# Two attentions of sixteen heads: TensorE's and ScalarE's loops over head pairs written out

## The chip, the cores and the metric

One NeuronCore of a Trainium2 chip runs the whole kernel in one launch; all inputs and the output lie in HBM. The metric is the device time of one execution in microseconds, as the median of several. One execution was also profiled, and every number that is not one of those times is read from that profile. The core's engines are TensorE (PE; its weight loads stand apart as PEld), VectorE (DVE), ScalarE (ACT), GpSimd (POOL) and SyncE (SP), which issues most of the DMAs here. A small "q" behind an engine's name (SPq) means its sequencer, the part that waits, branches and issues.

## The reference

Four sequences of 1024 tokens with 128 features run through four blocks: a causal attention of 16 heads of 8, a mixture of experts, a second attention (not causal), and a three-step feed-forward stage with low-rank corrections. Each block's input is normalised, and its output normalised again and added.

```python
x = x + _layernorm(_L0_attn_ref(_layernorm(x), Wq, Wk, Wv, Wo))        # causal, 16 heads of 8
x = x + _layernorm(_L0_ffn_ref(_layernorm(x), ...))                    # 16 experts, best 2, and a shared one
x = x + _layernorm(_L1_attn_ref(_layernorm(x), W_qkv, b_qkv, W_out, b_out))
x = x + _layernorm(_L1_ffn_ref(_layernorm(x), ...))
# in both attentions, for each of 4 x 16 = 64 heads:
logits = einsum('bhqd,bhkd->bhqk', q, k) * Dh ** -0.5                  # 1024 x 1024 a head
attn = exp(logits - max(logits)) / sum(exp(logits - max(logits)))
out = einsum('bhqk,bhkd->bhqd', attn, v)
```

## The kernel before

Every engine has its own program, and semaphores order them. Outside the attentions the work runs in two rounds of 16 tiles of 128 tokens. Inside an attention the unit is a pair of heads: there are PAIRS = 32 of them, and RING = 4 sets of buffers (Qop, Kop, Vop), so that pair p uses set p % 4.

For each pair and each of eight tiles of 128 keys, TensorE does three things that are interleaved by hand (`side_by_side`, `weigh`). `scores` (L1131) multiplies keys by queries, with the negated row maximum as three more rows of the product, so that the scores come out with the maximum already taken off. `maxima` (L1099) makes the scores of a later pair, two ahead (for the first units three ahead), the other way round, for VectorE to find their row maxima. `weigh` (L1153) multiplies the exponentials by the values. `masked` (L1080) adds the causal mask on diagonal tiles, in the first attention alone.

ScalarE takes the exponential of each block of scores (`weights`, L677), copies the maxima that TensorE has turned (`maxima_copy`, L665) and evicts a pair's context (L697, one for each pair, so that its times mark the pairs). VectorE reduces the maxima (L898). GpSimd splits them into three bf16 parts and stages the values. SP, in one order written out by hand, moves for each pair the turned maxima into rows of the next pair's Qop (`load_maxima`, L413, two transfers), loads Q and K of the pair four ahead (`load_pair`, L402 and L404, twelve transfers, once the scores that used the set are done) and stores the context (L443, four transfers, once it is evicted). TensorE waits for the maxima's rows (`mrow_ready`) ahead of the next pair's first scores.

On each engine the first 28 pairs are a hardware loop over seven groups of four pairs, with the semaphore values worked out in registers from the loop's counter. On TensorE, ScalarE and SP the last four pairs are written out after the loop, since the work that runs ahead ends there. TensorE's loop is closed by a branch on L1203, ScalarE's by one on L702. VectorE's, GpSimd's and SP's loops (L908, L582, L448) have bodies of their own. `attention` and `attention_exp` are called twice, for at1 (causal) and at2.

Of the kernel before, what the change touches and what calls it, by code (L numbers as in the profile page):

```python
# [34 lines left out]
PAIRS = B * H // 2  # L35
RING = 4
# [28 lines left out]
def stack_kernel(nc, A, out):  # L65
    ctx = ExitStack()
    with ctx:
# [552 lines left out]
        def _(act):  # L620
# [40 lines left out]
            def attention_exp(act, at):  # L661
                def maxima_copy(n, s):

                    act.wait_ge(at.mT_ready.handle, at.mT_ready.at(n, 1))
                    act.activation(mst[s][:], at.bank[None][0:2 * 3 * TB, 0:P], ACT.Copy)\  # L665
                        .then_inc(at.mT_copied.handle, 1)

                def weights(p, kt, i, e):

                    a, pars = at.steps[kt][i]  # L670
                    width = at.width[kt][0]
                    c = sum(width[:pars[0]])
                    n = sum(width[par] for par in pars)
                    act.wait_ge(at.t_ready.handle, at.t_ready.at(p, e + 1))
                    if i == 0:
                        act.wait_ge(at.pv_done.handle, at.pv_done.at(p, kt + 1 - 4))
                    act.activation(by_head(Pr[kt % 4])[:, a, c:c + n], at.bank[e][:, 0:n], ACT.Exp)\  # L677
                        .then_inc(at.exp_done.handle, 1)

                def pair(it, u, last):  # L680

                    p = it * RING + u
                    e = 0
                    for kt, blocks in enumerate(at.steps):
                        for i in range(len(blocks)):
                            if e >= 2:
                                weights(p, kt, i, e)
                            e += 1
                        if kt == TURN and not last:
                            maxima_copy(p + 1, (u + 1) % 2)  # L690
                    if not last:
                        weights(p + 1, 0, 0, 0)
                        weights(p + 1, 0, 1, 1)
                    act.wait_ge(at.pv_done.handle, at.pv_done.at(p, TB))
                    s = at.ctx_stored[u % 2]
                    act.wait_ge(s.handle, s.at(it * 2 + u // 2, 0))
                    act.activation(cst[u % 2][:], pv, ACT.Copy).then_inc(at.ctx_evac.handle, 1)  # L697

                maxima_copy(0, 0)
                weights(0, 0, 0, 0)  # L700
                weights(0, 0, 1, 1)
                with act.Fori(0, PAIRS // RING - 1) as it:  # L702
                    for u in range(RING):
                        pair(it, u, False)
                for u in range(RING):
                    pair(PAIRS // RING - 1, u, u == RING - 1)


            act.wait_ge(const_made.handle, 1)
# [18 lines left out]
            act.activation(fWT[:, 4:6, :], bank[7][:, 0:2 * P], ACT.Copy).then_inc(ffn_t_copied.handle, 1)  # L728
            act.activation(bias_mean[:], bank[7][:, 2 * P:2 * P + NB], ACT.Copy).then_inc(ffn_t_copied.handle, 1)
            attention_exp(act, at1)  # L730

            with act.Fori(0, ROUNDS) as it:
# [25 lines left out]
                for u in range(CH):  # L758
                    act.wait_ge(s_proj.handle, s_proj.at(it, u + 1))
                    o = 0 if u % 2 == 0 else 3  # L760
                    for side, s, b in ((0, SCALE, bq_scaled[:]), (1, 1.0, bqkv[:, 1:2])):
                        act.activation(qk[:, side, cols(u)], bank[o + side], ACT.Identity, scale=s, bias=b)
                        last = act.activation(parts[:, 0, side, cols(u)], bank[o + side], ACT.Identity, scale=s, bias=b)
                    last.then_inc(s_first.handle, 1)
            attention_exp(act, at2)

            with act.Fori(0, ROUNDS) as it:
# [276 lines left out]
        def _(pe):  # L1044
# [28 lines left out]
            def attention(at, beside={}):  # L1073
# [31 lines left out]
                def turn_maxima(n, s, before=None):  # L1105
                    pe.wait_ge(at.m_split.handle, at.m_split.at(n, 4))
                    if before is not None:
                        pe.wait_ge(at.exp_done.handle, before)
                    pe.matmul(at.bank[None][0:2 * 3 * TB, 0:P], mp[s][:].rearrange("p a j t -> p (a j t)"), identb[:],
                              start=True, stop=True)\  # L1110
                        .then_inc(at.mT_ready.handle, 1)
# [25 lines left out]
                def weigh(p, u, kt, half):  # L1137

                    if half == 0:
                        pe.wait_ge(at.exp_done.handle, at.exp_done.at(p, sum(map(len, at.steps[:kt + 1]))))  # L1140
                        if kt == 0:
                            pe.wait_ge(at.v_staged.handle, at.v_staged.at(p, 1))
                            pe.wait_ge(at.ctx_evac.handle, at.ctx_evac.at(p, 0))
                    n, j0 = at.width[kt]
                    for par in range(2):
                        lo, hi = max(j0[par], 2 * half), 2 * half + 2
                        if lo >= hi:
                            continue
                        stop = kt + 1 == TB or at.width[kt + 1][1][par] >= hi
                        for a in range(2):  # L1150
                            k = 2 * par + a
                            c = par * n[0] + (lo - j0[par]) * P
                            last = pe.matmul(pv[32 * k:32 * k + 32, lo * P:hi * P], Vop[u][:, kt, a, :],  # L1153
                                             by_head(Pr[kt % 4])[:, a, c:c + (hi - lo) * P], start=kt == 0 and half == 0,
                                             stop=stop, tile_position=(0, 32 * k), skip_group_check=True)
                    if half:
                        last.then_inc(at.pv_done.handle, 1)

                def side_by_side(p, u, kt, a, ahead, last_pair=False):

                    for half in range(2):
                        scores(p, u, kt, 1 - a, half, last_pair)
                        if ahead is not None:
                            maxima(*ahead, kt, a, half)

                def pair(it, u, ahead, ahead_next, last):

                    p = it * RING + u
                    later = lambda n: (it + (u + n) // RING, (u + n) % RING)
                    second = later(2) if ahead else None  # L1170
                    third = later(3) if ahead_next else None
                    for kt in range(TB):
                        if kt:
                            side_by_side(p, u, kt, 0, second, last)
                            weigh(p, u, kt - 1, 0)
                        side_by_side(p, u, kt, 1, second, last)
                        if kt:
                            weigh(p, u, kt - 1, 1)
                        if kt == TURN and not last:
                            turn_maxima(p + 1, (u + 1) % 2, at.exp_done.at(p, at.before[None] + 1))  # L1180
                    if third is not None:
                        s = at.loaded[third[1]]
                        pe.wait_ge(s.handle, s.at(third[0], 16 * LOADS))
                    if not last:
                        pe.wait_ge(at.mrow_ready.handle, at.mrow_ready.at(p + 1, 32))
                        side_by_side(p + 1, (u + 1) % RING, 0, 0, third)
                    weigh(p, u, TB - 1, 0)
                    weigh(p, u, TB - 1, 1)
# [11 lines left out]
                pe.wait_ge(at.loaded[2].handle, at.loaded[2].at(0, 16 * LOADS))  # L1200
                pe.wait_ge(at.mrow_ready.handle, at.mrow_ready.at(0, 32))
                side_by_side(0, 0, 0, 0, (0, 2))
                with pe.Fori(0, PAIRS // RING - 1) as it:  # L1203
                    for u in range(RING):
                        pair(it, u, True, True, False)
                for u in range(RING):
                    pair(PAIRS // RING - 1, u, u < 2, u < 1, u == RING - 1)


            with pe.Fori(0, ROUNDS) as it:  # L1210
# [29 lines left out]
            def banks_read():  # L1240
                pe.wait_ge(ffn_t_copied.handle, 5)

            pe.wait_ge(a_evac.handle, a_evac.at(ROUNDS, 0))
            attention(at1, {(0, TB - 1): turn_low_rank, (1, 1): lambda: merge_low_rank(0),
                            (1, 3): lambda: merge_low_rank(1), (1, TB - 1): banks_read})

# [73 lines left out]
            pe.wait_ge(s_first.handle, s_first.at(ROUNDS, 0))  # L1320
            pe.wait_ge(s_v.handle, s_v.at(ROUNDS, 0))
            attention(at2)

            with pe.Fori(0, ROUNDS) as it:
# [79 lines left out]
```

## Time and profile before

| | us |
|---|---|
| median of 3 runs | 1912.02 |
| lowest and highest of them | 1910.8, 1917.06 |
| the profiled execution | 1917.38 |
| its span, first to last instruction | 1915.8 |

| stage | from, to (us) | length | clock |
|---|---|---|---|
| start, projections | 0 to 81 | 81 | 0.87 |
| first attention | 81 to 640 | 559 | 0.87 |
| middle, two rounds | 640 to 1034 | 394 | 0.83 |
| second attention | 1034 to 1716 | 682 | 0.93 |
| last stage, two rounds | 1716 to 1915.8 | 200 | 0.78 |

The stages are cut by eye at the windows that the profile was asked for. The clock is the mean share of TensorE's 2.4 GHz that was granted in a stretch; single records are 1.0 or 0.5 (2.4 or 1.2 GHz). In a row of 40 slices a digit is the busy share of a slice in tenths, 9 being 90% or more. A row of the windows gives the stretch, its length, the busy time of each engine with its count of instructions, then the clock, the busy share of the DMA engines and GB/s. A row of the timeline gives start, length, engine, line, operation, what is written from what, shapes, count, and in brackets the idle time before it and what ended it. A row of waits gives who waited for whom, the total, how often and the longest. "Issue" is idle time for which the profile names no releaser.

### The profile page before, as it was taken

What the parts mean: (1) busy time and instruction counts of PE and PEld (TensorE: products, weight loads), DVE (VectorE), ACT (ScalarE), POOL (GpSimd) and SP (SyncE); (2) the same over time, 40 slices, a digit from 0 to 9 for tenths busy, and PEclk for the clock granted to TensorE, in tenths of its full rate; (3) what the DMA queues carried; (4) which work ended last, traced back from release to release, by engine and by line L of the source; (5) the groups of instructions that cost most, each with busy time, mean ns of one, the idle gap of its engine ahead of it and who ended that gap; (6) DMA issues with size and microseconds to landing.
All of it is one profiled execution on the core that took longest, in us unless ns stands there. A gap on an engine that the chain in (4) does not pass through costs nothing.

```text
span 1915.8 us, 43755 instructions
## 1 busy us (share of the span) xinstructions
PE 1555.1 (81%) x14368; PEld 640.0 (33%) x14376; DVE 1344.5 (70%) x1884; ACT 1162.8 (61%) x2355; POOL 170.5 (9%) x416
## 2 busy tenths in 40 slices
PE   3588988898999489747975699999999999975655
PEld 2344444444444244334432122222222222213332
DVE  3656767676674344664456798999989989907776
ACT  4346767676676232243223398898988989973444
POOL 4300000000010000020001000000000000000000
PEclk9669989899897679977996699999999999997878
DMA  4421111111110300032003111111101101021000
GB/s 109 144 46 35 33 33 32 35 30 34 28 39 11 92 1 1 1 47 54 0 0 45 23 30 25 29 27 24 32 25 30 26 24 32 15 51 45 10 12 22
DMA packets 104540, 63.63 MB, mean 33 GB/s; under 512 B 69600, under 2 KB 85168, under 8 KB 104336
## 3 DMA queue, kind: packets, MB, share of 16 engines
q1 hardware_dynamic: 100976, 57.46, 12.6%
q8 instruction: 141, 2.31, 0.5%
q0 software_dynamic: 1616, 1.89, 0.4%
q10 hardware_dynamic: 1744, 1.45, 0.3%
q14 instruction: 63, 0.52, 0.1%
HBM read 40.03 MB, written 19.92 MB: 31 GB/s over the span
## 4 chain that ended last, share of the span: by engine, by line
PE 62%; DVE 13%; SPq 9%; issue 7%; ACT 5%; DMA 3%; ACTq 1%; DVEq 0%; POOL 0%; POOLq 0%
PE bank L1153 21%; PE bank L1131 18%; PE bank L1280 3%; PE wide L1266 3%; SPq L443 3%; PE bank L1266 3%; SPq L404 3%; DVE negm L898 3%; PE wide L1099 2%; ACT Pr L677 2%; SPq L402 2%; DVE st L815 2%; DVE qk L881 2%; PE wide L1046 2%; DMA Qop<-mst 1%
## 5 line engine op out<-in xcount | busy, mean ns | idle before, releaser
L898 DVE TENSOR_REDUCE negm<-wide 128x1 f32<-128x1024 f32 (+3 forms) x896 | 952.7, 1104 | 201.5 <-PE wide L1080 145.6
L677 ACT ACTIVATE Pr<-bank 128x512 f32<-128x512 f32 (+3 forms) x1792 | 883.3, 552 | 219.3 <-PE bank L1080 106.4
L1131 PE MATMUL bank<-Qop,Kop 51*128 51x512 bf16 (+3 forms) x1984 | 572.7, 357 | 71.8 <-issue 44.1
L1099 PE MATMUL wide<-Kop,Qop 48*128 48x512 bf16 (+3 forms) x1792 | 553.9, 386 | 49.1 <-DVE negm L898 40.9
L1153 PE MATMUL bank<-Pr,Vop 128*32 128x256 f32 (+1 forms) x6912 | 563.5, 390 | 6.7 <-ACT Pr L677 4.5
L1131 PEld LDWEIGHTS bank<-Qop,Kop 51*128 51x128 bf16 x1984 | 146.6, 95 | 426.2 <-ACT Pr L677 312.1
L1153 PEld LDWEIGHTS bank<-Pr,Vop 128*32 128x32 f32 x6912 | 146.5, 110 | 245.5 <-issue 129.2
L1099 PEld LDWEIGHTS wide<-Kop,Qop 48*128 48x128 bf16 x1792 | 126.6, 95 | 106.3 <-DVE negm L898 80.9
L1046 PE MATMUL wide<-ident,xn 128*128 128x128 f32 x128 | 30.3, 422 | 107.7 <-DVE xn L833 107.7
L1080 PE MATMUL bank<-masks,identb 64*128 64x128 bf16 (+1 forms) x512 | 105.6, 214 | 0.0
L1080 PE MATMUL wide<-masks,identb 64*128 64x128 bf16 (+1 forms) x512 | 105.2, 214 | 0.0
L1080 PE MATMUL bank<-masks,identx 64*128 64x64 bf16 (+1 forms) x512 | 103.2, 209 | 0.0
L1080 PE MATMUL wide<-masks,identx 64*128 64x64 bf16 (+1 forms) x512 | 102.6, 209 | 0.0
L534 POOL COPY Vop<-Vs 128x128 f32 (+1 forms) x64 | 18.2, 291 | 913.2 <-ACT cst L697 913.1
L642 ACT ACTIVATE sd<-var,eps_col 128x16 f32<-128x16 f32 x16 | 4.9, 308 | 138.4 <-DVE var L825 138.4
L904 DVE RECIPROCAL rec<-den 128x64 f32<-128x64 f32 x16 | 8.7, 543 | 100.5 <-DMA den<-ctxT 100.5
L745 ACT ACTIVATE Pr<-wide 128x512 f32<-128x512 f32 (+1 forms) x36 | 21.5, 597 | 85.0 <-PE wide L1268 63.0
L745 ACT ACTIVATE Pr<-bank 128x512 f32<-128x512 f32 (+1 forms) x36 | 21.5, 597 | 83.9 <-PE wide L1268 66.0
L593 POOL TENSOR_TENSOR x<-x,yl 128x512 f32<-128x512 f32 x16 | 26.2, 1635 | 478.5 <-ACT yl L646 477.7
L1280 PE MATMUL bank<-Pr,wd 128*128 128x512 f32 x128 | 66.2, 599 | 2.5 <-DVE Pr L1005 2.5
L1070 PE MATMUL wide<-WT,Pr 128*128 128x128 f32 x128 | 23.3, 366 | 50.4 <-DVE Pr L927 50.4
L1046 PEld LDWEIGHTS wide<-ident,xn 128*128 128x128 f32 x128 | 24.9, 221 | 112.0 <-DVE xn L833 112.0
(212 smaller groups left out, 1590.8 us busy)
## 6 DMA issues: line engine op xcount, KB each, us to landing
ctxT<-cst SPq DMA_DIRECT2D x256, 18.0 KB
scr_0q<-parts SPq DMA_DIRECT2D x4, 768.0 KB, 4.0
scr_0k<-parts SPq DMA_DIRECT2D x4, 768.0 KB, 5.3
Qop<-scr_0q SPq DMA_DIRECT2D x64, 48.0 KB
Kop<-scr_0k SPq DMA_DIRECT2D x64, 48.0 KB
scr_1q<-parts SPq DMA_DIRECT2D x64, 48.0 KB, 2.3
scr_1k<-parts SPq DMA_DIRECT2D x64, 48.0 KB, 2.3
Qop<-scr_1q SPq DMA_DIRECT2D x64, 48.0 KB
```

Source lines behind the costliest of these rows:

```text
L404: sp.dma_start(Kop[u][r:r + DH * n, :], k.unsqueeze(1).to_broadcast([DH, n, T]))\
L443: sp.dma_start(dst, cst[u % 2][32 * k:32 * k + DH + 1, :].rearrange("r (j i) -> r j i", i=P))\
L677: act.activation(by_head(Pr[kt % 4])[:, a, c:c + n], at.bank[e][:, 0:n], ACT.Exp)\
L745: act.activation(sil[n % 2][0:rows, :], bank[3 * (n % 2)][0:rows, :], ACT.Silu).then_inc(e_sil.handle, 1)
L898: dve.tensor_reduce(negm[u % 2][:, heads[0]:heads[-1] + 1, qt], src, AX.X, ALU.max, negate=True)\
L1046: return pe.transpose(dst, src, ident[:])
L1080: last = pe.matmul(out[:, c], eye[rows, :], masks[rows, kind, s, c], start=False, stop=s == 1)
L1099: last = pe.matmul(w[:, 0:m], Qop[u][rows, tok(qt)], Kop[u][rows, c:c + m], start=True, stop=not diag)
L1131: last = pe.matmul(at.bank[e][:, c:c + n[par]], Kop[u][rows, tok(kt)], q, start=True, stop=not diag)
L1153: last = pe.matmul(pv[32 * k:32 * k + 32, lo * P:hi * P], Vop[u][:, kt, a, :], by_head(Pr[kt % 4])[:, a, c:c + (hi - lo) * P], start=kt == ...
L1266: pe.matmul(bank[o + i], w[:, 2 * q - 2:2 * q, :].rearrange("d e i -> d (e i)"), xT[:, cols(u)], start=True, stop=True)
L1280: pe.matmul(bank[6], wd[:, q - 1, :] if q else swd[:], h2[n % 2][0:rows, :], start=q == 0, stop=q == EP).then_inc(e_down.handle, 1)
```

## The change

TensorE's and ScalarE's loops over seven groups, with the written-out group behind them, become one list of all 32 pairs that is laid out when the program is built. Both attentions are made by the same two functions, so four loops go: two on TensorE, two on ScalarE. With the pair's number known at build time, each wait has a constant value and needs no register. The order of the work of each engine is the same; the programs of the other engines are the same.

```diff
@@ -699,11 +699,8 @@
                 maxima_copy(0, 0)
                 weights(0, 0, 0, 0)
                 weights(0, 0, 1, 1)
-                with act.Fori(0, PAIRS // RING - 1) as it:
-                    for u in range(RING):
-                        pair(it, u, False)
-                for u in range(RING):
-                    pair(PAIRS // RING - 1, u, u == RING - 1)
+                for p in range(PAIRS):
+                    pair(p // RING, p % RING, p == PAIRS - 1)
@@ -1200,11 +1197,8 @@
                 side_by_side(0, 0, 0, 0, (0, 2))
-                with pe.Fori(0, PAIRS // RING - 1) as it:
-                    for u in range(RING):
-                        pair(it, u, True, True, False)
-                for u in range(RING):
-                    pair(PAIRS // RING - 1, u, u < 2, u < 1, u == RING - 1)
+                for p in range(PAIRS):
+                    pair(p // RING, p % RING, p + 2 < PAIRS, p + 3 < PAIRS, p == PAIRS - 1)
```

`pair(it, u, ...)` on either engine makes all work of pair it * RING + u; TensorE's arguments say whether the maxima of the pair two ahead and three ahead are made along with it, and whether it is the last.

## Rows read from the trace of the kernel before

**Rows 1.** The page: span, busy time of each engine, slices of TensorE and clock.
```profile
span 1915.8 us, 43755 instructions
...
PE 1555.1 (81%) x14368; PEld 640.0 (33%) x14376; DVE 1344.5 (70%) x1884; ACT 1162.8 (61%) x2355; POOL 170.5 (9%) x416
...
PE   3588988898999489747975699999999999975655
...
PEclk9669989899897679977996699999999999997878
```

**Rows 2.** The page: chain that ended last, shares of the span by engine.
```profile
PE 62%; DVE 13%; SPq 9%; issue 7%; ACT 5%; DMA 3%; ACTq 1%; DVEq 0%; POOL 0%; POOLq 0%
```

**Rows 3.** Windows from the eviction of pair 0 to pair 28's, first and second attention.
```profile
137.56:585.68 448.12, 405.92 (x5800) 205.12 (x5797) 321.67 (x343) 314.05 (x729) 39.52 (x157) 0.93 0.13 33
1105.45:1657.09 551.64, 523.33 (x5406) 140.01 (x5404) 516.79 (x455) 494.97 (x953) 39.13 (x156) 0.97 0.11 27
```

**Rows 4.** Lines L1203 and L702, their branches: ns shortest/median/longest, first and last start.
```profile
L1203 PEldq COMPARE_BRANCH  x14: 83/3632/4027, 182.0 to 1637.6; - x14
...
L702 ACTq COMPARE_BRANCH  x14: 40/45/50, 183.2 to 1638.7; - x14
```

**Rows 5.** Timeline at a boundary of the second attention, TensorE, then ScalarE.
```profile
1160.13 1.07 PE L1153 MATMUL bank<-Pr,Vop 128*32 128x256 f32 x16
1164.44 0.38 PE L1131 MATMUL bank<-Qop,Kop 51*128 51x512 bf16 x1 [3.24 <-issue]
...
1164.86 0.60 ACT L677 ACTIVATE Pr<-bank 128x512 f32<-128x512 f32 x1 [3.00 <-PE bank L1131]
```

**Rows 6.** TensorE's waits, 126 to 520 us, then 1100 to 1640 us.
```profile
PE bank L1131 <- issue: 19.2, 6, 3.5
...
PE bank L1131 <- issue: 17.3, 6, 3.2
```

**Rows 7.** Windows of single pairs of the second attention, cut at evictions.
```profile
1105.45:1124.03 18.58, 18.07 (x195) 4.92 (x193) 18.30 (x17) 17.62 (x35) 1.13 (x5) 1.00 0.11 27
1124.03:1142.69 18.66, 18.26 (x195) 4.94 (x193) 18.46 (x17) 17.62 (x34) 1.09 (x5) 1.00 0.12 28
...
1161.27:1185.62 24.35, 21.13 (x195) 5.42 (x197) 18.65 (x17) 17.84 (x34) 1.12 (x5) 0.86 0.09 23
1638.59:1657.09 18.50, 18.17 (x195) 4.78 (x193) 18.35 (x17) 17.90 (x35) 2.21 (x9) 1.00 0.10 26
```

**Rows 8.** TensorE's waits, 1640 to 1712 us.
```profile
PE bank L1131 <- ACT Pr L677: 1.8, 4, 0.7
```

**Rows 9.** Windows of four pairs of the first attention, cut at evictions.
```profile
459.90:526.56 66.66, 60.34 (x832) 29.79 (x829) 46.03 (x50) 45.03 (x106) 5.61 (x22) 0.90 0.13 32
526.56:585.68 59.12, 55.12 (x832) 28.26 (x829) 45.89 (x50) 44.44 (x105) 7.02 (x27) 1.00 0.14 35
```

**Rows 10.** Timeline of SP, 551 to 568 us, then of TensorE at 569 us.
```profile
554.25 0.32 SPq L402 DMA_DIRECT2D Qop<-scr_0q  x1
...
562.39 4.06 SPq L443 DMA_DIRECT2D ctxT<-cst  x4
...
569.44 0.38 PE L1131 MATMUL bank<-Qop,Kop 51*128 51x512 bf16 x1 [0.94 <-DMA Qop<-mst]
```

**Rows 11.** Windows of TensorE behind a wait for the maxima.
```profile
343.50:352.50 9.00, 8.72 (x74) 0.63 0.18 49
...
540.00:549.00 9.00, 8.52 (x113) 1.00 0.19 51
```

**Rows 12.** Windows of single pairs of the first attention, cut at evictions.
```profile
345.22:361.98 16.76, 16.63 (x211) 7.84 (x208) 11.47 (x13) 11.31 (x27) 1.64 (x6) 0.80 0.11 27
...
541.69:555.85 14.16, 13.81 (x212) 7.07 (x208) 11.46 (x13) 11.13 (x28) 1.65 (x6) 1.00 0.13 32
```

**Rows 13.** The page: the DMA queue that fetches instructions for TensorE: packets, MB.
```profile
q8 instruction: 141, 2.31, 0.5%
```

## What the trace of the kernel before says of the change

> **What bounds the kernel now.** I read the page first, for the stages: two attentions (from about 81 to 640 us and from 1034 to 1716 us) hold TensorE near nine tenths busy, and the row of granted clocks is not full inside them [rows 1]. The chain that ended last is 62% TensorE, and 7% of the span is "issue", time for which the profile names no releaser [rows 2]. So I looked for where that issue time lies. The windows cut at the evictions of the context (L697, one for each pair of heads) hold 448.1 us for pairs 1 to 28 of the first attention and 551.6 us for those of the second [rows 3]; these are the stretches in which both loops run. The branch that closes TensorE's loop (L1203) takes 83 ns when it is not taken, and the median of the 14 is 3.6 us; ScalarE's own (L702) shows 40 to 50 ns, but ScalarE does nothing for 3.00 us behind it in the second attention [rows 4, 5]. TensorE's timeline there is the picture to keep: 16 context matmuls from 1160.13, then 3.24 us of nothing, then scores at 1164.44 [rows 5]. Six such waits in each attention are 19.2 and 17.3 us, all put down to "issue" [rows 6]. Each loop runs seven times, so it branches back six times: the count fits.
>
> A stop of TensorE costs more than its own length. The pair at a boundary of the second attention takes 24.35 us at a mean granted clock of 0.86, its neighbours 18.66 at 1.00 [rows 7]: 5.7 us dearer, of which 3.2 is the stop and the rest is work done at 1.2 GHz until the clock is back at 2.4 GHz.
>
> The best witness is already in the kernel: the last four pairs of each attention are written out, on both engines, with constant waits. Nothing there waits for issue on TensorE: the longest stop of the second attention's is 0.7 us, for ScalarE [rows 8]. That group is what the change makes of all eight.
>
> **Second attention.** Pair 28, which is written out and does the same as a pair in the loop, takes 18.50 us from eviction to eviction [rows 7]. It is a pair in which ScalarE is busy for 17.90, TensorE for 18.17 and VectorE for 18.35, so nothing underneath the branch will let it go much faster, and nothing holds it slower. 28 x 18.50 = 518.0 against 551.6: **33.6 us less**. Six boundaries give about 31 of it, the rest is the step from 18.58 to 18.66 us of a loop's pair to 18.50, as registers are no longer added up for each wait. If VectorE, whose loop stays, holds the pairs at the loop's mean of about 18.6, 2.8 us of this are not had.
>
> **First attention.** Here the last wait is another one. The four pairs from 526.56 to 585.68 cross no branch that is taken and run at clock 1.00: 59.12 us, against 66.66 for the group before with its boundary [rows 9]. 7 x 59.12 = 413.8 against 448.1: **34.3 us less**, if the clock stays up.
>
> What is late next is the row of maxima. SP starts on a pair's twelve loads at 554.25, its four stores run from 562.39 to 566.45, then come the two transfers of the maxima, and TensorE's next scores start at 569.44 after 0.94 us of waiting for them [rows 10]. SP starts when the scores of a pair are done, and its 14 us of issuing and the landing end after the next pair's work; so TensorE waits once in two pairs, behind every odd one. The 59.12 us hold two such waits already. But half of them lie now at the boundaries, where the branch covers them: after the change there are 14 in the stretch that stand alone.
>
> Their price is the clock, and the trace answers both ways. Seven waits stand alone now, one in each iteration, behind the second pair. After four of them the next 9 us ran at 1.00; after three of them at 0.62 or 0.63, though the waits look alike [rows 11] (one row of each kind stands). A pair that begins with a fall of the clock takes 16.76 us, one without 14.16 [rows 12]: 2.6 us each. Three in seven of 14 is 6 falls, 15.6 us given back. The ends are none (0 us) and all 14 (36.4 us); I take 15.6, from the nearest rows there are. **First attention: 34.3 - 15.6 = 18.7 us less.**
>
> **What costs nothing.** Order of work, tiles, transfers and waits stay, on every engine; no wait is added and no queue is passed. What TensorE and ScalarE execute is what they executed, less the register work and the branches. The programs grow in memory, but TensorE fetches its program as it runs already now: 141 packets and 2.31 MB [rows 13]. The rest of the kernel (start, middle stage, last stage, pairs 29 to 31, and the first pair with its wait for the first maxima) is not touched.
>
> **Sum.** 33.6 + 18.7 = 52.3 us. The profiled execution took 1917.4 us, 1.6 more than its span of 1915.8; by it, 1865. It was 5.4 us over the median of the three runs, 1912.0, and slower than all three, which I read as one in which the clock fell more often than usual. From the median I take the same 52.3: **1860 us**.
>
> **The rivals.**
> 1. *The first attention gives all of it back.* Every wait for the maxima is followed by the lower clock: 36.4 us against 34.3. Then only the second attention gains: 1912 - 33.6 + 2.1 = 1880 us. For it: three of seven. Against it: the last group of the first attention ran through with no fall, and four of seven waits had none. Chance 0.14 for 1874 and above.
> 2. *Nothing to measure.* The 3 us behind a branch were not fetching but a wait that the profile doesn't name, and the same wait stands in the written-out program, or the program is laid out as it was. Only the branch instruction itself is saved: at most 0.1 us (83 ns not taken) for each of 12, some 1 us: 1911 us. Against it: the seventh time the branch falls through, the same pair follows, and no stop comes (83 ns, and 18.50 us for the pair). Chance 0.03. On this the Trainium skill has a price too: "Advanced Engine Details and Errata", section Control Flow Timing, puts a compare-and-branch at about 108 ns; by that alone 12 would give 1.3 us, and the time would be about this rival's. The trace does not agree for taken branches of this loop: its median is 3.6 us.
> 3. *Slower: straight-line fetching does not keep up.* If programs that are never run twice make TensorE stop at each new piece of its program, the price is a stop for each packet of the attentions. They hold about nine tenths of the matmuls, so some 126 of 141 packets; at the 2.9 us of a usual boundary stop that is 365 us, 2277 in all; it decides from 52.3 / 126 = 0.4 us a packet. For it: it is the same fetching that stops the branch. Against it: a group is already about ten packets long, so that an iteration fetches its body anew, and in the written-out group of the second attention no stop is longer than 0.7 us [rows 8]. Chance 0.04.
>
> **How the numbers follow.** Forecast with its own spread (1844 to 1874): 0.76; rival 1: 0.14; rival 2: 0.03; rival 3: 0.04; the remaining 0.03 is a faster end, where the half-clock pairs 30 and 31 of the first attention begin at another phase and stay at full clock. The range runs from no fall at all (1912 - 67.9 = 1844) to all 14 falls with the second attention at 18.6 us (1880 + 2.8 = 1883). Faster by over 0.3%, which is about what a measurement of this kernel can tell from no change: 0.93; within: 0.03; slower: 0.04.
>
> **What would show it.** In the profile after, L1203 and L702 should have no branches; evictions of the second attention should be 18.5 us apart from pair 1 to pair 31, with clock 1.00 throughout, and "issue" waits over 2 us inside the loops' stretches should be gone on both engines. In the first attention four pairs should take 59 us where the clock holds and 62 to 65 where it falls once or twice, with the waits for the maxima, about 1 us each, behind odd pairs. The prediction is wrong if stops appear about every 16 KB of TensorE's program, if VectorE or ScalarE makes the second attention's pairs longer than 18.6, or if the waits for the maxima grow.

## The result, and the profile after

The changed kernel takes 1850.26 us (median of 4 runs, 1846.18 to 1863.59), the kernel before 1914.54 beside it (4 runs, 1910.8 to 1918.87): 0.9676 of the time, 95% interval 0.962 to 0.9731. The profiled execution took 1852.77 us, its span is 1851.2. Measured again later on another occasion, the ratio was 0.9692 (0.9625 to 0.976).

The page of the kernel after, to be held against [rows 1, 2, 13]: span, busy times, slices of TensorE and its clock, the queue that fetches instructions for TensorE, and the chain's shares.

```profile
span 1851.2 us, 39594 instructions
...
PE 1527.2 (82%) x14376; PEld 626.8 (34%) x14376; DVE 1341.8 (72%) x1884; ACT 1165.7 (63%) x2355; POOL 170.7 (9%) x416
...
PE   3489999999999389648966699999999999965655
...
PEclk9669999999996689867986599999999999987878
...
q8 instruction: 107, 1.75, 0.4%
...
PE 71%; DVE 13%; ACT 7%; issue 5%; DMA 1%; ACTq 0%; SPq 0%; DVEq 0%; POOL 0%; POOLq 0%
```

The engines do the same work (the counts of activations and VectorE instructions agree, those of matmuls but for 8 that the trace before lacks); 4161 instructions fewer are on record, those of registers, branches and waits. The clock's row shows 9s through pairs 1 to 28 of both attentions, 139 to 555 us and 1064 to 1620 us. SP has left the chain, from 9% to 0%; that does not say that nobody waits for it, since the waits for its maxima now count as issue (below). TensorE fetches 34 packets of 16 KB less, which fits a program that no longer goes back for its body. The experiments below show whose saving it is: 107 packets with TensorE's pairs alone written out (e1_pe_only), 141 with ScalarE's alone (e2_act_only), 122 with two branches back for each attention (e3_body8).

Windows of the kernel after, cut as [rows 3, 7, 9]: both stretches from pair 0 to pair 28, one pair of the second attention (its fourth, where a boundary was), then one group of four pairs of the first.

```profile
138.18:549.97 411.79, 385.40 (x5800) 196.82 (x5797) 320.49 (x343) 310.51 (x730) 39.58 (x157) 0.99 0.14 36
1071.70:1589.70 518.00, 508.75 (x5406) 133.86 (x5404) 514.71 (x455) 501.32 (x953) 39.15 (x156) 1.00 0.11 28
...
1127.20:1145.70 18.50, 18.17 (x195) 4.78 (x193) 18.35 (x17) 17.91 (x35) 1.12 (x5) 1.00 0.10 27
...
199.02:257.62 58.60, 54.47 (x832) 27.94 (x829) 45.85 (x50) 44.31 (x106) 5.70 (x22) 1.00 0.14 36
```

The second attention went from 551.64 to 518.00 us, the first from 448.12 to 411.79. TensorE's waits say why, first in the first attention (126 to 580 us), then in the second (1072 to 1590 us):

```profile
PE bank L1128 <- issue: 18.8, 25, 1.3
...
PE bank L1128 <- ACT Pr L677: 5.1, 22, 0.3
```

In the second attention no wait for issue is left, and the longest of any kind is 0.3 us, against six of 17.3 us in all [rows 6]. In the first there are 25, against six and 14 for the maxima before, but none over 1.3 us. They are no fetching: the wait for the maxima now has a constant, and the profile finds no releaser for it and calls it issue. The timeline of SP and of TensorE at one of them shows what it is, and behind it the line of SP that goes with TensorE's at 569.44 in [rows 10]:

```profile
267.62 1.63 SPq L413 DMA_DIRECT2D Qop<-mst  x2
...
270.60 0.37 PE L1128 MATMUL bank<-Qop,Kop 51*128 51x512 bf16 x1 [0.56 <-issue]
```

```profile
566.50 1.60 SPq L413 DMA_DIRECT2D Qop<-mst  x2
```

SP has issued the maxima's second transfer at 269.25, and 1.35 us later TensorE goes on; before it was 1.34 (568.10 to 569.44), and there the profile named the transfer as the releaser.

The stages that the change does not touch moved too. The kernel before, then after: from the first attention's last eviction to the second's first, and from the second's last to the end.

```profile
639.62:1105.45 465.83, 333.15 (x1298) 152.56 (x1307) 265.96 (x626) 133.96 (x256) 34.12 (x30) 0.80 0.15 27
1712.42:1915.80 203.38, 110.76 (x368) 63.69 (x368) 134.60 (x303) 82.21 (x137) 14.01 (x10) 0.78 0.11 29
```

```profile
603.38:1071.70 468.32, 336.34 (x1304) 151.44 (x1306) 266.08 (x626) 134.23 (x257) 34.14 (x30) 0.79 0.15 27
1645.03:1851.20 206.17, 114.92 (x368) 66.19 (x368) 134.68 (x303) 82.28 (x137) 14.01 (x10) 0.77 0.11 29
```

They cost 2.5 and 2.8 us more, at a clock 0.01 lower. That is their own spread: another profile of the same kernel after (e9_after, below) has 464.12 and 200.77. The span's account: 33.6 + 36.3 less in the attentions, 5.3 more in these two, and nothing else above 1 us: 64.6, the difference of the spans.

### The profile page after: what moved, and what is told of

The parts are those of the page before. It is cut to its first block, busy times and chain, and to the rows that moved or that the text cites. A ratio compares the mean times of both kernels' runs of the same rounds, so it can differ in the third digit from the quotient of the medians.

```text
span 1851.2 us, 39594 instructions
## 1 busy us (share of the span) xinstructions
PE 1527.2 (82%) x14376; PEld 626.8 (34%) x14376; DVE 1341.8 (72%) x1884; ACT 1165.7 (63%) x2355; POOL 170.7 (9%) x416
## 4 chain that ended last, share of the span: by engine, by line
PE 71%; DVE 13%; ACT 7%; issue 5%; DMA 1%; ACTq 0%; SPq 0%; DVEq 0%; POOL 0%; POOLq 0%
PE bank L1150 26%; PE bank L1128 19%; ACT Pr L677 4%; PE bank L1274 4%; PE wide L1260 3%; PE bank L1260 3%; DVE negm L895 3%; PE wide L1096 3%; DVE st L812 2%; DVE qk L878 2%; PE wide L1043 2%; PE bank L1077 1%; ACT cst L697 1%; PE wide L1077 1%; DVE yl L830 1%
## 5 line engine op out<-in xcount | busy, mean ns | idle before, releaser
L1128 PE MATMUL bank<-Qop,Kop 51*128 51x512 bf16 (+3 forms) x1984 | 551.1, 347 | 38.8 <-issue 25.5
L1096 PE MATMUL wide<-Kop,Qop 48*128 48x512 bf16 (+3 forms) x1792 | 538.2, 376 | 50.5 <-DVE negm L895 40.9
L1150 PE MATMUL bank<-Pr,Vop 128*32 128x256 f32 (+1 forms) x6912 | 551.4, 383 | 3.8 <-ACT Pr L677 0.4
L1128 PEld LDWEIGHTS bank<-Qop,Kop 51*128 51x128 bf16 x1984 | 141.2, 94 | 378.0 <-ACT Pr L677 274.3
L1096 PEld LDWEIGHTS wide<-Kop,Qop 48*128 48x128 bf16 x1792 | 119.2, 94 | 110.6 <-DVE negm L895 85.8
L742 ACT ACTIVATE Pr<-wide 128x512 f32<-128x512 f32 (+1 forms) x36 | 21.5, 596 | 85.0 <-PE wide L1262 76.5
L742 ACT ACTIVATE Pr<-bank 128x512 f32<-128x512 f32 (+1 forms) x36 | 21.5, 596 | 84.0 <-PE wide L1262 75.6
L1000 DVE TENSOR_TENSOR Pr<-Pr,wide 128x512 f32<-128x512 f32 x32 | 22.0, 688 | 57.2 <-ACT Pr L742 57.2
```

The source lines that it names most:

```text
L742: act.activation(sil[n % 2][0:rows, :], bank[3 * (n % 2)][0:rows, :], ACT.Silu).then_inc(e_sil.handle, 1)
L1096: last = pe.matmul(w[:, 0:m], Qop[u][rows, tok(qt)], Kop[u][rows, c:c + m], start=True, stop=not diag)
L1128: last = pe.matmul(at.bank[e][:, c:c + n[par]], Kop[u][rows, tok(kt)], q, start=True, stop=not diag)
```

## The experiments

**One engine's pairs written out, the other's loop kept.** What does each engine's branch cost by itself? e1_pe_only puts ScalarE's loop back into the kernel after:

```diff
-                for p in range(PAIRS):
-                    pair(p // RING, p % RING, p == PAIRS - 1)
+                with act.Fori(0, PAIRS // RING - 1) as it:
+                    for u in range(RING):
+                        pair(it, u, False)
+                for u in range(RING):
+                    pair(PAIRS // RING - 1, u, u == RING - 1)
```

> TensorE's pairs written out, ScalarE's loop put back. Theory (each engine stops by itself behind a taken branch whose target it no longer holds): in the second attention ScalarE idles about 2.7 us at each of 6 boundaries, so those pairs take about 21.2 us instead of 18.5, and the stretch of 28 pairs 518 + 16 + up to 3 for the register waits, some 535 us; in the first attention ScalarE's branch showed no stop of its own before, so nothing there; about 1868 us in all. Rival (ScalarE idled only because TensorE did): the second attention stays at 518 to 521 us, the total at about 1850.

1880.39 us (1873.38 to 1886.66), 0.9816 of before (0.9775 to 0.9857). Windows: the second attention's stretch, two of its pairs behind a boundary, and the first attention's stretch. Then ScalarE's waits in the second attention, and both engines' timeline at the first boundary.

```profile
1070.42:1609.93 539.51, 516.03 (x5406) 138.21 (x5404) 516.60 (x455) 494.35 (x952) 38.90 (x156) 0.98 0.11 27
1126.02:1146.90 20.88, 18.27 (x196) 4.92 (x193) 18.56 (x17) 17.71 (x34) 1.11 (x5) 1.00 0.11 25
1202.49:1226.05 23.56, 21.16 (x196) 5.07 (x193) 18.75 (x17) 17.84 (x34) 1.12 (x5) 0.86 0.10 23
137.89:554.94 417.05, 392.05 (x5800) 196.55 (x5797) 320.36 (x343) 311.75 (x729) 39.34 (x157) 0.98 0.15 35
```

```profile
ACT Pr L677 <- issue: 12.4, 6, 2.2
```

```profile
1128.79 1.09 ACT L677 ACTIVATE Pr<-bank 128x512 f32<-128x512 f32 x2 [2.18 <-issue]
...
1129.44 0.39 PE L1131 MATMUL bank<-Qop,Kop 51*128 51x512 bf16 x1 [2.52 <-ACT Pr L677]
```

The theory holds: with TensorE ready, ScalarE stops at six boundaries for about 2.1 us of "issue" each, and now TensorE waits for it. Before, that wait was put down to TensorE, because TensorE's own stop ended later. The stretch is 21.5 us longer than 518.0, some 4 more than expected, since at four of the six boundaries TensorE, left without work, fell to the lower clock (23.56 us at 0.86 at the dearest, against 20.88 at 1.00). In the first attention ScalarE has no wait for issue at all; the stretch of 417.05 us lies within those of the kernel after (408.0 to 421.5, below).

e2_act_only is the other half: TensorE's loop put back, ScalarE's pairs written out.

> ScalarE's pairs written out, TensorE's loop put back. Theory: TensorE's stops of about 3 us and the lower clock behind them stay at all 12 boundaries, so 450 and 550 us for the two stretches and 1910 to 1915 us in all. Rival (the two engines share the cost, or ScalarE's branch sets it): about half of the gain comes, 1880 us or so.

1919.75 us (10 runs, 1904.48 to 1923.92), 1.0012 of before (0.9978 to 1.0045). Windows of both stretches, and TensorE's waits in the second attention:

```profile
135.88:583.90 448.02, 404.58 (x5800) 206.53 (x5797) 321.58 (x343) 313.29 (x729) 39.47 (x157) 0.92 0.14 33
1107.01:1659.71 552.70, 526.10 (x5406) 136.28 (x5404) 516.67 (x455) 502.49 (x952) 39.04 (x156) 0.96 0.11 27
```

```profile
PE bank L1128 <- issue: 17.2, 6, 3.4
```

Nothing comes of ScalarE alone, as the theory has it. The two halves give 0% and 1.8%, both together 3.2%: ScalarE's stop is hidden under TensorE's and comes out when that goes.

**A body of eight pairs.** e3_body8 tells the branches apart from the register waits: TensorE's loop has three turns instead of seven, and ScalarE stays written out.

```diff
-                for p in range(PAIRS):
+                with pe.Fori(0, PAIRS // RING // 2 - 1) as it:
+                    for u in range(2 * RING):
+                        pair(it * 2 + u // RING, u % RING, True, True, False)
+                for p in range(PAIRS - 2 * RING, PAIRS):
                     pair(p // RING, p % RING, p + 2 < PAIRS, p + 3 < PAIRS, p == PAIRS - 1)
```

> As the kernel after, but TensorE loops three times over bodies of eight pairs and has the last eight written out: 2 taken branches an attention instead of 6 or 0, while 24 of 32 pairs keep their register waits. Theory (the cost goes with the taken branches): about 5 us each in the second attention, 528 us for its stretch, 5 to 6 each in the first, 1870 us in all. Rival (the cost lies in working out wait values in registers, or in a loop's pairs as such): three quarters of the cost stays, about 1898 us.

1872.17 us (1867.4 to 1877.07), 0.9771 (0.9731 to 0.981). Its windows: the stretches of the first and the second attention, and the second's pair behind its first boundary; then the loop's branches in both attentions (ns).

```profile
138.51:560.29 421.78, 390.01 (x5799) 200.93 (x5797) 321.04 (x343) 311.29 (x729) 39.30 (x157) 0.98 0.14 35
1077.97:1607.84 529.87, 514.36 (x5406) 134.82 (x5404) 515.85 (x455) 501.56 (x952) 38.90 (x156) 0.99 0.11 28
1208.00:1231.73 23.73, 21.01 (x195) 5.29 (x197) 18.57 (x17) 18.03 (x35) 1.12 (x5) 0.86 0.09 22
```

```profile
L1200 PEldq COMPARE_BRANCH  x6: 83/3376/3971, 242.8 to 1514.3; - x6
```

The kernel before has a shorter loop on TensorE too, the middle stage's two rounds, and its branch (ns):

```profile
L1248 PEldq COMPARE_BRANCH  x2: 83/156/230, 831.5 to 1025.1; - x2
```

The branches carry the cost: two of them leave 11.9 us where six left 33.6. The boundary shown is 5.15 us above a loop's pair of 18.58; two of them make about 10, and the rest is 0.08 us for each pair in the loop (18.58 against 18.50), for the register waits. The first attention's stretch is 10.0 us longer than the profile after's: the pairs behind its two boundaries took 18.38 and 19.42 us, and the loop's other pairs are a little dearer there too. A taken branch is not dear by itself: L1248, taken once, took 0.23 us, behind a round with 516 matmuls (640 to 844 us), where four pairs of the attentions hold 780 and 832. So the price goes with a long body, as it would if the start of the body had to be fetched again; where the border lies was not tried.

**What holds the first attention.** In the kernel after, TensorE waits behind nearly every pair, not every other. e5_maxima_first moves SP's two transfers of maxima between the loads and the stores:

```diff
                 load_maxima(sp, at, 0, 0, 0)
+                load_maxima(sp, at, 1, 1, 1)
                 with sp.Fori(0, PAIRS // RING - 1) as it:
                     for u in range(RING):
-                        load_maxima(sp, at, it * RING + u + 1, (u + 1) % RING, (u + 1) % 2)
                         load_pair(sp, at, it + 1, u)
+                        load_maxima(sp, at, it * RING + u + 2, (u + 2) % RING, u % 2)
                         store(it, u)
```

(the last group likewise)

> On the kernel after, SP issues a pair's two transfers of maxima between its twelve loads and its four stores instead of behind the stores. Theory (in the first attention the pair's rate is set by a chain over two pairs: scores done, 12 loads, 4 stores, maxima, landing, next scores but one; TensorE's waits are what is left over of it, however it is split): the maxima land some 4 us earlier, TensorE's 25 waits there go, pairs take 14.0 to 14.1 us, the stretch of 28 pairs 394 instead of 412, with no fall of the clock but the first, and about 1834 us in all; the second attention stays at 518.0. Rival (TensorE's own work or the twelve loads set the rate and the waits only show it): 410 us and 1850.

1839.19 us (1833.42 to 1842.02), 0.9596 of before (0.9553 to 0.9638). Windows of the first attention's stretch and of its first four pairs; TensorE's waits, 126 to 560 us; SP's timeline at pairs 12 and 13.

```profile
136.08:536.44 400.36, 383.54 (x5800) 197.02 (x5797) 320.53 (x343) 310.42 (x730) 37.85 (x152) 0.99 0.15 36
...
136.08:191.43 55.35, 54.25 (x832) 28.13 (x829) 45.45 (x49) 44.30 (x106) 4.34 (x20) 1.00 0.14 36
```

```profile
PE bank L1129 <- issue: 9.2, 18, 1.3
```

```profile
300.63 1.69 SPq L413 DMA_DIRECT2D Qop<-mst  x2
302.62 4.05 SPq L443 DMA_DIRECT2D ctxT<-cst  x4
307.38 0.33 SPq L402 DMA_DIRECT2D Qop<-scr_0q  x1
...
315.29 1.68 SPq L413 DMA_DIRECT2D Qop<-mst  x2
```

The first four pairs take 55.35 us, 13.84 each, with no wait: that is TensorE's own work. Then the waits come back, and the stretch is 400.4 us, not 394. From one pair's maxima to the next SP needs 14.66 us here, and in the whole stretch the profile lists no wait of SP; in the kernel before SP waited 45.0 us of it, in the kernel after still 11.0. What SP issues for a pair takes longer than TensorE's pair, so SP falls behind in this order as in the other. By this its count of issues holds the rate.

e8_pool_store tries that: with the edit of e5 and that of e6 (next), GpSimd issues the four stores, after it has split a pair's maxima. SP's store goes (so does the credit that stood for the first two stores, with ScalarE's wait for it):

```diff
-                        store(it, u)
...
+                def store(p, u):
+                    pool.wait_ge(at.ctx_evac.handle, at.ctx_evac.at(p, 1))
+                    for k in range(4):
...
+                        pool.dma_start(dst, cst[u % 2][32 * k:32 * k + DH + 1, :].rearrange("r (j i) -> r j i", i=P))\
+                            .then_inc(at.ctx_stored[u % 2].handle, 16)
```

> The two edits together, and the four stores of a pair's context issued by GpSimd instead of SP. Theory (with the maxima ahead, what still holds the first attention is the number of SP's issues, 14.2 to 14.4 us a pair, against 13.84 us of TensorE's own work): without the stores SP issues some 10 us a pair, all pairs take 13.84 us, the first attention's stretch 388 us, TensorE's waits behind the maxima are gone and the clock stays up; about 1815 us in all, the second attention at 518.0. Rival (GpSimd issues too slowly or too late): its splitting of the maxima or its staging of values comes late, pairs of either attention get longer, and the whole is slower than 1825 us.

1818.02 us (1813.73 to 1820.03), 0.9516 of before (0.9453 to 0.9579): the lowest median here. Windows of the two stretches and of one group of four pairs; TensorE's waits, 126 to 560 us; SP's waits, 136 to 523 us; GpSimd's issues of the stores (ns).

```profile
135.93:523.35 387.42, 379.70 (x5800) 196.53 (x5797) 320.50 (x343) 310.07 (x729) 100.17 (x269) 1.00 0.15 38
...
1041.87:1559.87 518.00, 508.87 (x5406) 133.79 (x5404) 514.88 (x455) 501.09 (x953) 99.70 (x268) 1.00 0.11 28
...
246.62:302.00 55.38, 54.27 (x832) 28.11 (x829) 45.88 (x50) 44.33 (x106) 14.26 (x38) 1.00 0.15 38
```

```profile
PE bank L1131 <- ACT Pr L679: 6.4, 30, 0.6
```

```profile
SPq L402 <- PE bank L1080: 103.7, 27, 4.0
```

```profile
L562 POOL DMA_DIRECT2D ctxT<-cst x256: 537/539/655, 137.8 to 1618.0; - x128
```

387.42 us, 0.6 from what was expected; the waits for maxima are gone, the clock stays at 1.00, and SP, which had no wait in e5, now waits 27 times for TensorE's scores, 3.8 us each. So SP's issuing set the first attention's rate in e5, and all but set it in the kernel after; without it 13.84 us a pair are left. The trace before had that number already: pair 29, written out and with no loads left for SP to issue, took 13.84 us (585.68 to 599.52).

**VectorE's branch in the middle stage.** In the kernel after VectorE stands 4.6 us between the two rounds of the middle stage, behind its own branch. e6_dve_middle writes these two rounds out:

```diff
-            with dve.Fori(0, ROUNDS) as it:
+            for it in range(ROUNDS):
                 project_norm(dve, pj1, it)
```

> On the kernel after, VectorE's loop over the two rounds of the middle stage is written out too. Theory (any engine stops behind a taken branch whose target it no longer holds; VectorE idles 4.06 us from this one branch to its next row): the 4 us between the two rounds go, the middle stage takes 464 us instead of 468 from the last eviction of the first attention to the first of the second, the rest is the same. Rival (something else is late at that point, such as the loads of the context): 468 us stays.

1852.57 us, no gain that one run shows. VectorE's lines L924 (first multiplication of the round) and L954 (the gate), groups of 780 to 860 us, first in the kernel after, then here; then GpSimd's timeline here.

```profile
L924 DVE TENSOR_TENSOR Pr<-Pr 128x512 f32<-128x512 f32 x4 | 2.5, 686 | 4.6 <-issue 4.6
L954 DVE TENSOR_TENSOR wgt<-bank,gate_b 128x256 f32<-128x256 f32 x1 | 0.4, 425 | 8.3 <-PE bank L1251 8.3
```

```profile
L924 DVE TENSOR_TENSOR Pr<-Pr 128x512 f32<-128x512 f32 x4 | 4.4, 1166 | 0.0
L954 DVE TENSOR_TENSOR wgt<-bank,gate_b 128x256 f32<-128x256 f32 x1 | 0.4, 425 | 10.6 <-PE bank L1251 10.6
```

```profile
815.18 2.63 POOL L526 TENSOR_TENSOR parts<-qk,parts 128x1024 bf16<-128x1024 f32 x1 [1.89 <-DVE parts L879]
```

The stop is gone, 4.6 us. Of that 1.9 us went to the four multiplications, one of which took 2.61 us and now runs beside GpSimd's subtraction, and 2.3 to a longer wait for TensorE's gate products. The middle stage took 465.6 us; the kernel after took 464.1 in another profile without this edit. Whether anything is left is not shown.

e7_both has the edits of e5 and e6.

> The edits of the two runs before together on the kernel after. If both theories hold and the gains add: 394, 518.0 and 464 us for the three stretches, and about 1830 us in all; if one of the gains is taken back elsewhere, 1834 to 1850.

1825.37 us (1823.55 to 1837.98), 0.9552 of before (0.95 to 0.9605). Against e5's profile the first attention's stretch is no shorter; most of what is less lies in its pairs 29 to 31, the second window here, which ran at full clock:

```profile
136.33:538.37 402.04, 383.74 (x5800) 196.62 (x5797) 320.58 (x343) 310.32 (x729) 37.84 (x152) 0.99 0.15 36
538.37:578.73 40.36, 38.58 (x496) 17.64 (x493) 12.33 (x17) 32.12 (x76) 2.85 (x10) 1.00 0.06 11
```

In e5's profile these three pairs took 54.0 us (536.44 to 590.39), in the kernel after 53.4. The middle stage took 467.06 us, not 464. So this run does not show that the two edits' gains add.

**The kernel after, twice more,** for the spread between its runs.

> The kernel after, unchanged, for a second profile. The second attention's stretch should be 518.0 us again, to 0.3 us. If falls of the clock in the first attention make the spread between its runs, the first attention's stretch should go with their number: some 407 us with none and 2.6 us more for each; if not, the spread must lie in the other stages.

> The kernel after once more, beside the one above on the same chip: 1846 to 1864 us, 518.0 us for the second attention's stretch and 407 to 416 us for the first's, by the number of falls of the clock.

1856.12 us in one run, and 1848.19 (1837.67 to 1854.25) in four. Windows of the first attention's stretch, e4_again, then e6_dve_middle (its first attention is that of the kernel after), then e9_after, and of the second's of e9_after; last, TensorE's waits of e9_after, 126 to 560 us:

```profile
137.93:553.28 415.35, 388.15 (x5800) 197.54 (x5797) 320.40 (x343) 310.68 (x730) 39.31 (x157) 0.98 0.14 35
```

```profile
137.61:559.10 421.49, 394.91 (x5800) 199.30 (x5797) 320.59 (x343) 311.21 (x730) 39.30 (x157) 0.96 0.14 35
```

```profile
136.44:544.45 408.01, 381.24 (x5800) 195.55 (x5797) 320.55 (x343) 310.10 (x729) 39.54 (x157) 1.00 0.14 36
...
1061.99:1579.99 518.00, 508.90 (x5406) 133.87 (x5404) 514.88 (x455) 501.18 (x952) 39.18 (x156) 1.00 0.11 28
```

```profile
PE bank L1128 <- issue: 19.1, 28, 1.4
```

With the mean clock at 1.00, 0.99, 0.98 and 0.96 the first attention's stretch is 408.0 (e9_after), 411.8 (the profile after), 415.4 (e4_again) and 421.5 us (e6). The clock fell 0, 2, 3 and 8 times in them, for some 3 to 7 us each, so a fall costs 1.7 to 2.4 us (13.5 / 8 and 7.3 / 3) and not 2.6. The same program thus gives anything from none to 8 falls. The second's stretch is 518.00 every time.

## Why the prediction was right or wrong, point by point

**Second attention: as predicted.** 33.6 us less was forecast and 33.64 measured. The written-out pair of 18.50 us was the right witness: every pair now takes it. e3 confirms the shares, six boundaries of 5 us and 0.08 us a pair for the registers.

**First attention: the wait and its price in clock were there, but two terms of the sum were sized wrong.** The stretch fell by 36.3 us, not 18.7, and both terms erred to the same side.

The first step that failed is "7 x 59.12 = 413.8". Without any fall the stretch takes 408.0 (e9_after), 5.8 less. In the second attention the base was a written-out pair; here it was a group of the loop, whose pairs still work out their waits in registers. That this is the difference fits e3, where TensorE alone loops: its pairs 17 to 23, in the loop and at full clock, take 14.67 us on average, against 14.78 before (59.12 / 4) and 14.57 in e9_after (408.01 / 28). It was not tried by itself.

The second is "Three in seven of 14 is 6 falls, 15.6 us given back". The profile after has two falls and gave back 3.8 (411.79 - 408.01). Six was no unlikely number: e6 had eight and gave back 13.5. So a part of the 11.8 us is luck of the execution that was profiled.

The working took the waits for the maxima to stay as they were, 14 of them, one in two pairs. They did not: there are 25, with 18.8 us in all against 15.1, so in sum they grew, which the prediction had named as a sign of being wrong; the longest went from 2.0 to 1.3 us. Over four pairs at full clock the sum hardly moved, 2.6 us before (0.92 at 540.13, 0.94 at 569.44, 0.78 at 584.21) and 2.7 in e9_after (19.1 / 7); what changed is how it is split. In the profile after the first waits too stand behind odd pairs alone (151.87, 181.11, 212.64 and 241.61 us), and from 256.15 on behind nearly every pair. My reading is that the boundary's stop had pushed them behind the odd pairs again in each group; I should have asked what sets the split. What brings the clock down is not settled: in e9_after 28 waits of up to 1.4 us passed at a clock of 1.00, in the profile after 25 of up to 1.3 us did not, and e6 had 20 of up to 2.3 us. With no waits for the maxima at all (e8_pool_store) the stretch ran at 1.00 throughout.

**SP's chain.** That it is what is late next was right, and e5 and e8 show it. That moving the maxima ahead would be enough was my expectation of e5, and it was wrong by 6 us: the number of issues counts, not their order alone. The prediction saw SP as a chain of two pairs that starts when scores are done; once TensorE was faster, SP had hardly any time left between them.

**ScalarE.** The prediction treated both engines' stops as one. Right for the sum, but it did not say that TensorE's alone would give little over a third: e1 leaves 21.5 of the second attention's 33.6 us.

**What costs nothing.** No stop for fetching appeared in the straight programs: rival 3 is out, as the second attention's longest wait of 0.3 us shows. Rival 2 (nothing to measure) is out by the result. Rival 1 (all of it given back by the clock) did not come: the most that any profile of these pairs gave back is the 13.5 us of e6. On the stops, the Trainium skill ("Runtime: NRT & Kernel Launch", section Instruction fetch mechanics) says that fetching ahead is sequential and hidden, and that a taken branch to a target outside the part of the program that is held has to wait for it. The trace agrees on both: the stops are gone with the branches, and ScalarE's branch, which is the same line in both attentions, stops in the second and not in the first, where its body is shorter (104 activations in four pairs on average, against 136). That its body then fits was not tried by itself.

**The stages not touched.** They added 5.3 us in this profile, where 0 was forecast; this is their spread from run to run, 464.1 to 468.3 and 200.8 to 206.2 us for the same kernel.

**The sum.** 52.3 us were forecast and 64.3 came (1914.54 - 1850.26): 17.6 more from the first attention (36.3 - 18.7), less 5.3 in the untouched stages, is 12.3 against the 12.0 that differ, the rest being the profile against the median. That 1860 came within 10 us owes something to the untouched stages, which hid 5.3 of the 17.6.

## What to carry to other kernels

Where the same work stands once in a loop and once written out, compare the two: the written-out copy shows, in the trace before, what unrolling gives. A stop of 3 us on two engines at once is paid once and must be removed from both; and price the lower clock behind a stop along with it. Do it for every stage that the loop runs in, and not for one alone. When a periodic stop goes, ask anew where the remaining waits fall, and look at how much idle time the queue behind them has left.

## What the runs showed of the hardware that was not expected

A stop of ScalarE is enough to bring TensorE's clock down: in e1 the pair behind a boundary took 20.88 us at 1.00 in one place, where TensorE had stood idle for 2.52 us, and 23.56 at 0.86 in another, where it had stood for 2.31.

Pairs 29 to 31 of the first attention, in which TensorE's making of maxima ends, take 53.4 us at a clock of 0.68 in the kernel after and 40.36 at 1.00 in e7_both: 13 us for the same work. What decides between the two was not tried.

VectorE's multiplications of 0.69 us took 1.17 on average, one of four the whole difference (2.61 us), when GpSimd's subtraction ran beside them (e6); that subtraction took 2.63 us, the three before it 2.12 to 2.14.
